# Two convolutions of a four-layer network as paired 64x64 TensorE tiles with exchanged parities, and f32 operands in two spectrum stages

## The edit

The chunks of layer 1 and of conv1 are taken in pairs, chunk k of the upper half of the image with chunk k+7 of the lower half. In the lower half (slots 28 to 55) the output of layer 1 has its row parities exchanged between the partition halves, so that the 64x64 blocks of the 3x3 kernel that are zero fall on the other tiles than in the upper half. `crossed` issues the blocks of both chunks as 64x64 tiles: a first part, a wait, a mixed part, a wait, and the rest. Layer 1 uses four banks. Stores of layer 3's input and of the output pick the sides by half. conv1 uses a second, rolled weight table (`P1t`) in the exchanged half.

The second and fourth spectrum stages take one f32 matmul with f32 data in place of three f16 ones; their inputs `z1` and `z3` are written once by ScalarE, and VectorE's two low parts are gone. The leaky ReLU takes one ScalarE instruction where it took two. Spectrum steps are dealt out anew (three with the paired chunks of layer 1 and one with its short one, four behind it, 11 with conv1), as are the splits of layers 0 and 3. The edge groups run one after another behind conv1. conv3 starts one pair earlier, and there are 16 pairs instead of 17.

The diff, cut to its core:

```diff
 W2SCALE = 64.0
-FFT_AT = 8
-FFT_L1 = K1 - FFT_AT
+MID = K0 // 2
+CROSSED = K0 // 2
+TWISTED = R * MID
+ORDER = [k + MID * lower for k in range(MID) for lower in range(2)] + [K1 - 1]
+PLACE = {k: n for n, k in enumerate(ORDER)}
+FFT_L1 = 4
 FFT_GAP = 4
-FFT_C1 = STEPS - FFT_L1 - FFT_GAP
-PAIRS = K1 + 2
+FFT_C1 = [1, 1, 2, 2, 2, 2, 1]
+PAIRS = K1 + 1
 L0_AT = 2
-HEAD = 6
+HEAD = 3
...
+def twisted(s):
+
+    return int(TWISTED <= s < HALF)
+
+
+def runs(s0, n):
+
+    cuts = sorted({s0, s0 + n} | {c for c in (TWISTED, HALF) if s0 < c < s0 + n})
+    return [(a, b - a, twisted(a)) for a, b in zip(cuts, cuts[1:])]
...
-    return [(dx, which, wp, rp) for dx in range(3) for which in whiches for wp, rp in ((0, 0), (0, 1), (1, 0))]
...
+    return [(dx, which, wp, rp) for which in whiches for dx in range(3) for wp, rp in ((0, 0), (0, 1), (1, 0))]
...
+C1_TILES = {(0, 0): tile_products((0,)), (1, 0): tile_products((0, 1)), (0, 1): tile_products((0, 1)), (1, 1): tile_products((1,))}
...
-        z1 = sb("z1", [W, 2, 2, NB], F16)
+        z1 = sb("z1", [W, 2, NB], F32)
...
-        z3 = sb("z3", [H, 2, 2, NB], F16)
+        z3 = sb("z3", [H, 2, NB], F32)
...
+        L1B = PS[0:3] + PF[3:4]
...
+        def edge_slots(e):
+
+            return (U * e - U + 1, min(U, HALF - U * e + U - 1), 1) if e else (0, 2, HALF)
...
-            def layer1(i, k, back):
+            def crossed(half, step, done, first, second, between=None):
+
+                ahead = [[len(first[rg][column]) for rg in range(2)] for column in range(2)]
+                one, two = max(ahead[0]), max(ahead[1])
+
+                def issue(terms, column, t, opens, closes, signal):
+                    for rg in range(2):
+                        column_terms = terms[rg][column]
+                        if t < len(column_terms):
+                            acc, lhs, rhs = column_terms[t]
+                            last = t == len(column_terms) - 1
+                            mm = nc.tensor.matmul(acc, lhs, rhs, start=opens and t == 0, stop=closes and last)
+                            if last:
+                                mm.then_inc(signal, 1)
+
+                for t in range(one):
+                    issue(first, 0, t, True, False, half[0])
+                    issue(first, 1, t, True, False, half[1])
+                issue(first, 1, one, True, False, half[1])
+                if between:
+                    between()
+                eng.wait_ge(half[0], step)
+                eng.sem_inc(tiled, 1)
+                for t in range(one + 1, two):
+                    issue(first, 1, t, True, False, half[1])
+                    issue(second, 0, t - one - 1, False, True, done)
+                issue(second, 0, two - one - 1, False, True, done)
+                eng.wait_ge(half[1], step)
+                eng.sem_inc(tiled, 1)
+                rest = max(len(second[rg][column]) for rg in range(2) for column in range(2))
+                for t in range(rest):
+                    issue(second, 1, t, False, True, done)
+                    issue(second, 0, two - one + t, False, True, done)
+
+            def layer1_terms(k, bank_of, rg):
+
+                s0, n = chunk(k)
+                columns = []
+                for column in range(2):
+                    to = column ^ twisted(s0)
+                    acc = bass.AP(bank_of, column * C * 512, [[512, C], [W, n], [1, W]])
+                    terms = []
+                    for dx, which, wp, rp in C2_TILES[rg, to]:
+                        m = (dx * 2 + which) * 128 + to * C
+                        rhs = at(A, ASIZE, [[ROW, n], [1, W]], FRONT + (s0 + which) * ROW + rp * PITCH + dx - 1, rg * C, C)
+                        terms.append((acc, PKw[rg * C:(rg + 1) * C, wp, m:m + C], rhs))
+                    columns.append(terms)
+                return columns
+
+            def layer1(i, p, back):
                 b = i - 1
-                s0, n = chunk(k)
-                if k == 0:
+                if p == 0:
                     eng.wait_ge(fl[1], due(i, 1, 1))
                     eng.wait_ge(pads, due(i, 3, 3))
                     if back:
                         eng.wait_ge(c2_ev, due(i - 1, K1, K1))
-                eng.wait_ge(lo[1], due(i, TC[1], min(k + 1, K0)))
-                if k >= CB:
-                    eng.wait_ge(l1_ev, due(i, K1, k - CB + 1))
-                terms = conv_terms(PKw, lambda which, dx, part: win(A, s0 - 1 + which, n, part, dx - 1))
-                for t, (lhs, rhs) in enumerate(terms):
-                    if back and k == 0 and t == len(terms) // 2:
-                        average(3, b, 0)
-                    mm = nc.tensor.matmul(bank(PS[k % CB], n * W), lhs, rhs, start=t == 0, stop=t == len(terms) - 1)
-                mm.then_inc(l1_mm, 1)
-
-            def conv1(i, k):
-                s0 = R * k
-                if k == 0:
-                    eng.wait_ge(fl[2], due(i, 1, 1))
+                eng.wait_ge(lo[1], due(i, TC[1], min(p + MID + 1, K0)))
+                if p >= 2:
+                    eng.wait_ge(l1_ev, due(i, K1, 2 * p - 2))
+                if p == CROSSED:
+                    products(bank(L1B[2 * p % 4], W),
+                             conv_terms(PKw, lambda which, dx, part: win(A, HALF - 1 + which, 1, part, dx - 1))).then_inc(l1_mm, 1)
+                    return
+                eng.sem_inc(tiled, 1)
+                upper = [layer1_terms(p, L1B[2 * p % 4], rg) for rg in range(2)]
+                lower = [layer1_terms(p + MID, L1B[(2 * p + 1) % 4], rg) for rg in range(2)]
+                crossed(l1_half, due(i, 2 * CROSSED, 2 * p + 2), l1_mm, [upper[0], lower[1]], [lower[0], upper[1]],
+                        (lambda: average(3, b, 0)) if back and p == 0 else None)
+
+            def conv1_terms(k, bank_of, rg):
+
+                s0, columns = R * k, []
+                for to in range(2):
+                    terms = []
+                    for which in range(2):
+                        for r0, n, twist in runs(s0 + which, R):
+                            pi = rg ^ twist
+                            acc = bass.AP(bank_of, to * C * 512 + (r0 - which - s0) * W, [[512, C], [W, n], [1, W]])
+                            for dx, tap, wp, rp in C1_TILES[pi, to]:
+                                if tap == which:
+                                    m = (dx * 2 + which) * 128 + to * C
+                                    rhs = at(A, ASIZE, [[ROW, n], [1, W]], FRONT + (r0 + 1) * ROW + rp * PITCH + dx - 1, rg * C, C)
+                                    terms.append((acc, (P1t if twist else P1w)[rg * C:(rg + 1) * C, wp, m:m + C], rhs))
+                    columns.append(terms)
+                return columns
+
+            def conv1(i, j):
+                if j == 0:
+                    eng.wait_ge(fl[2], due(i, FOLDS[2], 2))
                     eng.wait_ge(t2_zero, due(i, 2, 1))
-                if k == K0 - 1:
+                if j == CROSSED - 1:
                     eng.wait_ge(t2_zero, due(i, 2, 2))
-                eng.wait_ge(lo[2], due(i, TC[2], min(k + 2, K1)))
-                if k >= CB:
-                    eng.wait_ge(c1_act, due(i, 2 * K0, 2 * (k - CB + 1)))
-                products(bank(PS[k % CB]), conv_terms(P1w, lambda which, dx, part: win(A, s0 + which, R, part, dx - 1)))\
-                    .then_inc(c1_mm, 1)
+                eng.wait_ge(lo[2], due(i, TC[2], min(2 * j + 4, K1)))
+                if j >= 1:
+                    eng.wait_ge(c1_act, due(i, K0, 2 * j - 1))
+                eng.sem_inc(tiled, 1)
+                upper = [conv1_terms(j, PS[2 * j % CB], rg) for rg in range(2)]
+                lower = [conv1_terms(j + MID, PS[(2 * j + 1) % CB], rg) for rg in range(2)]
+                crossed(c1_half, due(i, 2 * CROSSED, 2 * j + 2), c1_mm, [upper[0], lower[1]], [lower[0], upper[1]])
...
             def edges(i, b, e, back):
 
+                if e == 0:
+                    eng.wait_ge(lo[2], due(i, TC[2], K1))
+                    eng.wait_ge(t2_zero, due(i, 2, 2))
                 if e >= 4:
-                    eng.wait_ge(ed_act, due(i, 5 * EDGES, 5 * (e - 4) + 5))
+                    if e < EDGES:
+                        eng.wait_ge(ed_act, due(i, 5 * EDGES, 5 * (e - 4) + 5))
                 elif back:
                     per = FFTS * (2 if e == 1 else 1)
-                    eng.wait_ge(f_lo[e], due(b, per, per))
-                if e < UNITS:
-                    eng.wait_ge(lo[2], due(i, TC[2], min(2 * e + 3, K1)))
-                if e >= UNITS - 1:
-                    eng.wait_ge(t2_zero, due(i, 2, 2))
-                if e >= 1:
-                    eng.wait_ge(ed_half, due(i, 2 * UNITS, 2 * e))
-                eng.sem_inc(tiled, 1)
-
-                groups = [(e, 0)] * (e < UNITS) + [(e - 1, 1)] * (e >= 1)
-                terms = [(place, col, part) for place in range(2) for col in range(2) for part in range(2)]
-                for t, (place, col, part) in enumerate(terms):
```

(162 more changed lines are left out.)

351 lines of the change are left out of this document (185 added, 166 removed).

## What the kernel has to compute

```python
# layer 0: every channel is shifted by its own (dh, dw), then mixed 64 -> 64
sampled = x_padded[:, c, h + dh[c], w + dw[c]];  out = einsum('bchw,co->bohw', sampled, weight) + bias
# layer 1: one 3x3 kernel K, the same for every channel (depthwise, padding 1)
out = conv(x.reshape(B * C, 1, H, W), K[None, None])
# layer 2: two 3x3 convolutions 64 -> 64, and an edge term
edge = resize((3*a - b - c - d) * 0.5 of each 2x2 block, x.shape, 'bilinear')
h = bn1(conv3x3(x, w1, b1));  h = where(h > 0, h, alpha * h);  h = bn2(conv3x3(h, w2, b2))
out = x + h + edge
# layer 3: rfft2, a high-pass mask, product with the transform of a 3x3 weight, irfft2, bias
out = irfft2(einsum('bihw,oihw->bohw', fftshift(rfft2(x)) * mask, rfft2(weight, s=(H, W)))) + bias
```

## Where the time went without the edit

| | before |
|---|---|
| median of three runs | 8361.56 us |
| profiled execution, its own time | 8363.84 us |
| its span in the trace | 8361.7 us |
| TensorE busy | 7915.9 us (95%) |
| VectorE busy | 5436.3 us (65%) |
| ScalarE busy | 4104.9 us (49%) |
| GpSimd busy | 1969.6 us (24%) |
| mean granted TensorE clock | 0.989 of full speed |

### One profiled run, no edit

One profiled execution on the slowest core, in us unless ns is written; L12 is line 12 of the kernel. 1 busy time (PEld: TensorE's weight loads), 2 busy tenths in 40 slices (PEclk: granted clock), 3 DMA queues, 4 the chain that ended last, 5 costly groups with the idle time before them and its releaser, 6 DMA issues.

```text
span 8361.7 us, 242277 instructions
## 1 busy us (share of the span) xinstructions
PE 7915.9 (95%) x93440; PEld 4668.8 (56%) x93440; DVE 5436.3 (65%) x9877; ACT 4104.9 (49%) x8130; POOL 1969.6 (24%) x2286
## 2 busy tenths in 40 slices
PE   4999999999999999999999999999999999999996
PEld 2555555555555555555555555555555555555564
DVE  4766676666776666766666766667766666666653
ACT  2445554445554445544455544455544555444552
POOL 0222221222221222212222212222122222122221
PEclk9999999999999999999999999999999999999998
DMA  5455555655656555656555566556565555565534
GB/s 116 100 119 115 116 122 123 130 113 111 128 113 132 121 117 113 127 118 130 114 117 118 121 126 128 114 109 129 117 130 118 117 114 124 124 129 115 107 71 97
DMA packets 2001424, 983.31 MB, mean 118 GB/s; under 512 B 1966040, under 2 KB 1966793, under 8 KB 2000201
## 3 DMA queue, kind: packets, MB, share of 16 engines
q1 hardware_dynamic: 1722932, 841.36, 49.0%
q10 hardware_dynamic: 277266, 125.43, 7.3%
HBM read 544.12 MB, written 528.73 MB: 128 GB/s over the span
## 4 chain that ended last, share of the span: by engine, by line
PE 77%; DVE 9%; DMA 7%; issue 3%; ACT 2%; SPq 1%; ACTq 0%; DVEq 0%; POOL 0%; POOLq 0%
PE PS L493 33%; PE PS L639 19%; PE PS L634 11%; PE PS L539 9%; PE PS L578 5%; DMA rows<-stage 5%; DVE ST L1030 1%; DVE A L1074 1%; DVE stage L1074 1%; DMA planes<-rows 1%; DVE z L1151 1%; SPq L385 1%; DVE z L1165 1%; ACT stage L793 1%; DVE ystage L1170 1%
## 5 line engine op out<-in xcount | busy, mean ns | idle before, releaser
L639 PE MATMUL PS<-Hb,P2w 64*64 64x448 f16 x25920 | 1890.0, 342 | 6.6 <-PE PS L639 2.7
L634 PE MATMUL PS<-Y,P3w 64*64 64x448 f16 x25920 | 1820.7, 343 | 28.8 <-DMA Y<-rowsy 16.4
L539 PE MATMUL PS<-A,PKw 128*128 128x448 f16 x8640 | 1643.6, 346 | 61.9 <-issue 34.6
L493 PE MATMUL PS<-A,P1w 128*128 128x448 f16 x8064 | 1623.2, 354 | 15.9 <-DVE P1w L1103 15.9
L639 PEld LDWEIGHTS PS<-Hb,P2w 64*64 64x64 f16 x25920 | 1120.8, 105 | 596.9 <-issue 36.3
L793 ACT ACTIVATE last_tmp<-PS,PR 128x448 f32<-128x448 f32 (+1 forms) x480 | 295.1, 615 | 2215.1 <-PE PS L634 2215.1
L634 PEld LDWEIGHTS PS<-Y,P3w 64*64 64x64 f16 x25920 | 1040.6, 105 | 414.5 <-issue 130.6
L539 PEld LDWEIGHTS PS<-A,PKw 128*128 128x128 f16 x8640 | 805.2, 97 | 817.6 <-issue 69.3
L1138 DVE SCALAR_TENSOR_TENSOR X<-PS,PC,X 128x448 f32<-128x448 f32 (+1 forms) x480 | 316.6, 660 | 1413.4 <-PE PS L639 1413.4
L493 PEld LDWEIGHTS PS<-A,P1w 128*128 128x128 f16 x8064 | 752.9, 96 | 828.0 <-issue 64.8
L1030 DVE BATCH_NORM_STATS2 ST<-X 128x6 f32<-128x448 f32 (+1 forms) x1792 | 1045.9, 609 | 45.6 <-ACT X L793 26.1
(11 more groups left out here) (93 smaller groups left out, 8941.1 us busy)
## 6 DMA issues: line engine op xcount, KB each, us to landing
shifted<-stage SPq DMA_DIRECT2D x448, 232.0 KB, 4.5
planes<-rows SPq DMA_DIRECT2D x512, 203.0 KB, 3.8
moved<-shifted SPq DMA_DIRECT2D x2016, 50.8 KB, 2.2
A<-moved SPq DMA_DIRECT2D x441, 232.0 KB, 7.0
rowsy<-ystage SPq DMA_DIRECT2D x512, 199.5 KB, 3.4
X<-x SPq DMA_DIRECT2D x448, 224.0 KB, 4.2
Y<-rowsy ACTq DMA_DIRECT2D x352, 256.5 KB, 4.5
rows<-stage SPq DMA_DIRECT2D x384, 232.0 KB, 4.5
```

The costliest lines, as they stand in the source:

```text
L493: mm = nc.tensor.matmul(dst, lhs, rhs, start=opens and t == 0, stop=t == len(terms) - 1)
L539: mm = nc.tensor.matmul(bank(PS[k % CB], n * W), lhs, rhs, start=t == 0, stop=t == len(terms) - 1)
L634: mm = nc.tensor.matmul(acc, lhs, rhs, start=opens[0] and t == 0, stop=closes[0] and t == n1 - 1)
L639: mm = nc.tensor.matmul(acc, lhs, rhs, start=opens[1] and t == n1, stop=closes[1] and t == n1 + n2 - 1)
```

## On the chip

The edit cost 9.1% of the run time.

The change makes the kernel 9% slower: 9127.6 us median of four runs, against 8364.4 us of the kernel before on the same chip, ratio 1.0909 with a 95% interval of 1.0896 to 1.0923.

A forecast was written before the change was run, and what follows sets the result against it. TensorE, busy 95% of the span, was taken to bound the kernel. The terms gave 8362 - 580 - 100 + 150 + 250 = 8082 us, put at 8060 us because waits may overlap, range 7840 to 8280 us.

The forecast's parts named there:

- TensorE bounds the kernel, so a tile slot saved is time saved: Layer 1 and conv1: two chunks need 28 tile slots instead of 36, 7.2 to 5.9 us a pair, minus 580 us.
- the edge block: Edge groups in one block behind conv1: TensorE waits for evictions behind GpSimd, 8 us an image taken, plus 250 us.
- The waits for the low part of z1 mostly go: Spectrum stages: TensorE's 135.8 us of waits for z1's low part mostly vanish, minus 100 us.
- An f32 matmul is 0.1 to 0.2 us dearer than three f16 ones: Second and fourth spectrum stages: one f32 matmul replaces three f16 ones at 0.73 us, 1024 times, plus 150 us.
- One pair less is spent again: Pairs per image: the saved pair is lost, as fewer tiles cover the last splits and the fold before layer 1; zero.
- VectorE should not bind: VectorE loses work and GpSimd no longer runs beside its conv1 work, so it should not limit; no time given.
- strongest other side: Edge stalls of 15 us or more an image and f32 1 us dearer (plus 900 us): about 9100 us; slower 0.10.

## Review

### Why the prediction was wrong

All ratios here are of a kernel's time to that of the kernel before, timed beside it on the same chip; the change has 1.0909.

**The main cause.** The change cuts TensorE's work, but it deals the rest out in a new order in which TensorE stands at about eight places of every image, and in or behind many of these waits its clock falls to 1.2 GHz. The 784 us by which the profiled execution is longer are 572 us more waits, plus 367 us by which matmuls were stretched at the half clock, minus 155 us of work. Two runs show both parts. Putting two pieces of VectorE's and ScalarE's work behind layer 1 in another order, in the changed kernel with the 17 pairs of before and with no work added or left out, took 175 us off (9107.8 to 8932.4 us). Filling seven of the changed kernel's waits with 544 us of useless matmuls took the granted clock from 0.943 to 0.979 and the ratio from 1.0909 to 1.0690. With layer 1 and conv1 left as 128x128 matmuls, in the new order, the ratio is 1.1162 (that kernel leaves out the exchange of the parities and stands for the time alone); the f32 operands alone, in the old order, give 1.0207. What is left, about 9%, is put down to the new order by subtraction; no run has the new order alone, and the f32 operands cost less in it than in the old one (1.0909 with them, 1.0946 without).

**TensorE bounds the kernel, so a tile slot saved is time saved (forecast -580 us).** A slot is the time in which four 64x64 tiles run together. A pair of chunks was forecast at 5.9 us as tiles, its two inner waits counted, and takes 5.86 us at full clock. It was forecast at 7.2 us before and took 6.99 us: 3233 us are busy time with the drain at the end of each run of matmuls and some half clock in it, while a full matmul takes 0.194 us from start to start. So layer 1 and conv1 went from 3159 to 2653 us at full clock, -506 us. Put back to 128x128 in the new order the kernel takes only 2.5% more, about 212 us (279 us by the two traces). The traces, from two chips, have 412 us less work in all with tiles, 65 us more waits and 67 us more lost to the half clock, so about half of the 506 us arrived as time. This saving was oversized, but it did not turn the sign.

**The step that failed** is the one from work to time: the sum has the new order at the price of the edge block alone, 250 us, and no other new wait, while the new order as a whole goes with about 9% of the time. The profile before had TensorE at 95%, which was a property of its order too: spectrum steps and edge groups lay where VectorE, ScalarE and GpSimd needed time. By what TensorE waits ahead of, the 572 us more are mostly conv1 (+136 us), layer 3's tiles (+121), layer 1 behind VectorE's output (+83), waits for which the profile shows no releaser (+80) and the edge groups (+67). With 128x128 matmuls in the new order the waits for VectorE ahead of layer 1 and conv1 are as long as with tiles (97.5 and 151.2 us against 94.4 and 151.3 us), so the order opens them and not the shorter matmuls.

**The waits for the low part of z1 mostly go (forecast -100 us).** They went, but the mask and the split of the next stage stay on VectorE, and TensorE waited 191.4 us for that one, where it had waited 135.8 us for z1. In the spectrum step behind layer 1 VectorE had four splits of layer 0 and the last statistics in front of it, and TensorE stood 2.98 us. With the f16 stages put back in the new order TensorE waits 314 us for the low part of z1 alone, so f32 does shorten the chain; the new order lengthens it by more.

**An f32 matmul is 0.1 to 0.2 us dearer than three f16 ones (forecast +150 us).** Undersized. The two stages rose from 609 to 870 us at full clock, +261 us over 1024 products, 0.255 us each. A product takes 0.80 us from its start to the next matmul's (two instructions, 0.96 us with the drain). The Trainium skill, FP8 and Floating Point Precision, TensorE Precision Notes, lists true FP32 as four passes through the array. Four times the 0.194 us that a full f16 matmul of 448 columns takes in the trace before are 0.78 us, an estimate by that page, and the trace agrees. Alone in the old order f32 cost 2.1%; in the new order taking it out did not help (1.0946 without, 1.0909 with it), since by the two traces 251 us less work went with 306 us more waits.

**The edge block makes TensorE wait 5 to 13 us an image (forecast +250 us).** About right in size, only in part by the mechanism that was forecast. The waits in the edge groups are 86.7 us in all, 19.6 us of them without a releaser, and those ahead of layer 3's tiles 149.8 us, where the kernel before had 28.8 us: together about 7 us an image, 208 us more than before. Of the 149.8 us 63 are for ScalarE's eviction and 86 for the rows of layer 3, which ScalarE's queue loads; that both come late because of the edge block is argued from the order and was not run. The edge groups also need 69 us more work, not foreseen, because they are cut where the exchanged half begins.

**One pair less is spent again (forecast zero).** It costs: ahead of layer 1 TensorE waits 3.15 us in 30 of the 32 images, 94 us, where it had waited 11 us in all. But putting the 17 pairs back was no gain either (ratio 1.0899), because with conv3 a chunk behind conv2 the exchanged halves no longer line up and 36 tiles take 3.61 us instead of 1.91 us.

**VectorE should not bind.** Its load did fall, from 5436 to 4394 us; the leaky ReLU piece went from 1173 to 682 ns and the low part behind it from 1028 to 620 ns, with GpSimd no longer beside them. The trace before bears this out: there the 281 leaky ReLU pieces that no GpSimd instruction overlapped took 680 ns, and the 33 that lay wholly under one 2504 ns. But a total says nothing of the moment: VectorE at 48% was what TensorE waited for at the three longest regular seams (4.6 us ahead of conv1, behind the second weight table's fold, a spectrum step and the splits; 3.15 us ahead of layer 1; 2.98 us in the spectrum step behind it).

**The clock was no term at all.** It was 0.989 before, and the prediction took it as fixed. In the changed kernel it falls in or behind waits such as the 2.98 us, and 866 us of matmuls run at 1.2 GHz, against 131 us before. The Trainium skill, TensorE: Matmul & The Clock Gate, in its section Why this matters for your kernels, warns of long idle gaps between bursts of matmuls, which bring back the half rate; the trace agrees with the warning, but its falls also stand behind gaps shorter than those the page names, of 1.35 us. The forecast's strongest other side, a slower kernel at 9100 us, came near the measured time by luck, by a price of f32 and of the edge block that neither has: f32 costs 0.255 us a product more and not 1 us, the edge block about 7 us an image and not 15.

**What stays open.** How the 9% of the new order divides among its parts was not run: the edge block alone, the spectrum steps in twos beside conv1 (waits of 1.7 and 1.4 us an image), and the longer waits for the DMA of the planes were each seen in the trace only. Nor was it run how much the loading of instructions costs. Thirteen waits of 4.2 to 5.8 us inside layer 1 have no releaser, and packets of the instruction queue land in each of them; such waits ahead of layer 1 are 75.3 us with tiles and 21.9 us with 128x128 matmuls. They are likely a price of the tiles, which need three times as many matmuls there.

### What to carry to other kernels

A bounding engine at 95% is so in its order: when a change deals the work out anew, check at every seam whether the other engines finish in time, not whether their totals fit. Price each new wait of TensorE twice, as a wait and as half clock behind it: here 572 us more waits went with 367 us lost to the clock. Where a change both cuts work and reorders, run the reordering alone first; here it was worth about +9%, by subtraction, and the tiles -2.5%.

### What the runs showed of the hardware that was not expected

- 544 us of added matmuls on data that nobody reads made a kernel 2% faster, with the granted clock at 0.979 instead of 0.943.
- Single waits as short as 1.35 us, with busy work on either side, stand ahead of falls of the clock, but not every time. Counting a fall in the wait or within 5 us behind it, past the first 300 us, in the kernel after 23 of 54 waits of 1 to 1.5 us have one, and all 46 over 3.5 us; in the kernel before 1 of 26 of the short ones. The kernel after has 202 stretches at 1.2 GHz, the kernel before 33.
- An f32 matmul of 112x112x448 takes 0.80 us at 2.4 GHz from start to start, two instructions. With all drains in, it is 0.85 us against 0.59 us for three f16 ones (870 and 609 us at full clock over 1024).
- Four 64x64 tiles at a time keep the pace only when the work is even over the tiles: 36 tile matmuls took 1.91 us spread over four tiles and 3.61 us when the long columns fell on two.
- A VectorE instruction with two f32 inputs of 448 columns took 680 ns with GpSimd idle and 2504 ns wholly under a GpSimd instruction (kernel before).
